# Spreading the live keys' counts ahead of the first clamped count, and moving four expert steps to the first group of scans

## What was changed

In the first window TensorE spreads the live keys' counts before it does the first clamped count and its expert step, not after them. The experts' steps ahead of the first count become 5 in place of 9, and ACT takes 4 in place of 0 ahead of the exponentials of the first group; TensorE does its share of these four after the last clamped count, since it takes `sum(EXPERTS_SCANNING) + EXPERTS_CHAINED` steps there.

```diff
-EXPERTS_FIRST, EXPERTS_COUNTING, EXPERTS_SCANNING = 9, 1, (0, 4, 4, 4)
+EXPERTS_FIRST, EXPERTS_COUNTING, EXPERTS_SCANNING = 5, 1, (4, 4, 4, 4)
 EXPERTS_CHAINED = 2
...
             def window(i, first=False):
                 pe.wait_ge(S("onehots2"), every(i, 1, 1))
                 count(0, SW, 2).then_inc(S("counted2"), 1)
-                if first:
-                    clamped_turn(0)
 
                 pe.wait_ge(S("hist_ready"), every(i, 1, 1))
                 spread(hist64, 0, lows[:, 0, :], ident1)
                 spread(hist64, 64, lows[:, 1, :], tri1)
                 spread(hist64, 96, ones, ones).then_inc(S("cum_out"), 1)
                 if first:
+                    clamped_turn(0)
                     clamped_rest()
```

## The program it belongs to

```python
src = jnp.concatenate([edge_index[0], loops])
dst = jnp.concatenate([edge_index[1], loops])
e = jax.nn.leaky_relu(a_src[src] + a_dst[dst], negative_slope=0.2)
e_max = jax.ops.segment_max(e, dst, num_segments=M)
ee = jnp.exp(e - e_max[dst])
denom = jax.ops.segment_sum(ee, dst, num_segments=M)
alpha = ee / (denom[dst] + 1e-16)
msg = h[src] * alpha[:, :, None]
agg = jax.ops.segment_sum(msg, dst, num_segments=M).reshape(M, HEADS * NUM_EXPERTS) + b_gat
scores = _layernorm(agg, ln_gamma, ln_beta).reshape(M, HEADS, NUM_EXPERTS).mean(1)
topk_s, topk_i = jax.lax.top_k(scores, TOP_K)
w = jax.nn.softmax(topk_s, axis=-1)
for ei in range(NUM_EXPERTS):
    g = jnp.where(topk_i == ei, w, 0.0).sum(-1)
    hh = jax.nn.gelu(x @ W1[ei] + b1[ei], approximate=False)
    out = out + g[..., None] * (hh @ W2[ei] + b2[ei])
```

## The kernel as it stood

| | |
|---|---|
| median of 3 runs | 685.51 us (684.87 to 686.72) |
| the profiled execution's own time | 685.45 us |
| its span in the trace | 683.5 us |
| PE matmul busy | 466.0 us (68%) |
| DVE busy | 509.3 us (75%) |
| POOL busy | 283.5 us (41%) |
| ACT busy | 183.7 us (27%) |

### Its profile

One profiled execution on the slowest core, in us unless ns is written; L12 is line 12 of the kernel. 1 busy time (PEld: TensorE's weight loads), 2 busy tenths in 40 slices (PEclk: granted clock), 3 DMA queues, 4 the chain that ended last, 5 costly groups with the idle time before them and its releaser, 6 DMA issues.

```text
span 683.5 us, 7671 instructions
## 1 busy us (share of the span) xinstructions
PE 466.0 (68%) x2343; PEld 331.4 (48%) x2343; DVE 509.3 (75%) x1993; ACT 183.7 (27%) x322; POOL 283.5 (41%) x260
## 2 busy tenths in 40 slices
PE   3365767738578674758859999269999969965000
PEld 3144445525365554535646566147766736634000
DVE  1689999999886888889768900799773176973797
ACT  2740321414333151514302200000000033442144
POOL 4432051240401300010004777778887777338720
PEclk9995665956767797956655555555555555555555
DMA  7100002000000000000001000000000021102011
GB/s 223 50 1 8 1 4 70 1 8 4 7 6 1 12 1 3 1 3 1 4 14 31 9 9 8 9 5 3 2 5 8 10 52 38 32 14 32 12 33 31
DMA packets 28996, 13.11 MB, mean 19 GB/s; under 512 B 22938, under 2 KB 26889, under 8 KB 28562
## 3 DMA queue, kind: packets, MB, share of 16 engines
q1 hardware_dynamic: 21586, 9.65, 5.2%
q0 software_dynamic: 7360, 2.89, 3.4%
HBM read 8.17 MB, written 5.02 MB: 19 GB/s over the span
## 4 chain that ended last, share of the span: by engine, by line
DVE 50%; PE 38%; ACT 4%; POOL 3%; issue 3%; DMA 1%; DVEq 0%; ACTq 0%; SPq 0%; POOLq 0%
PE ps L886 16%; PE ps L911 8%; PE ps L900 7%; DVE h L1179 4%; DVE nv L1177 3%; POOL stat L482 3%; DVE ck L1232 3%; DVE key_a L1037 3%; PE ps L792 3%; DVE key_a L1038 2%; DVE ck L1233 2%; DVE arena L1354 2%; DVE arena L1168 2%; DVE key_b L1037 2%; DVE key_b L1038 2%
## 5 line engine op out<-in xcount | busy, mean ns | idle before, releaser
L530 POOL DMA_INDIRECT arena<-d_tab,si x132 | 128.8, 976 | 48.6 <-issue 40.0
L482 POOL TENSOR_TENSOR stat<-stat,half 128x4 f32<-128x4 f32 x24 | 32.1, 1340 | 272.0 <-DVE stat L1138 272.0
L792 PE MATMUL ps<-y_exp,arena 128*128 128x65 f32 x512 | 89.1, 347 | 60.2 <-DVE nv L1177 60.2
L886 PE MATMUL ps<-arena 128*128 128x128 bf16 x450 | 113.3, 432 | 18.0 <-DVE arena L1354 18.0
L792 PEld LDWEIGHTS ps<-y_exp,arena 128*128 128x128 f32 x512 | 86.5, 263 | 72.1 <-issue 68.9
L886 PEld LDWEIGHTS ps<-arena 128*128 128x128 bf16 x450 | 78.1, 174 | 55.0 <-DVE arena L1354 18.1
L571 ACT ACTIVATE arena<-ps 128x512 f32<-128x512 f32 (+2 forms) x65 | 36.7, 572 | 140.7 <-PE ps L900 93.8
L900 PE MATMUL ps<-arena,w_hid 65*128 65x512 f32 x64 | 58.7, 1080 | 5.3 <-ACT arena L571 5.3
L911 PEld LDWEIGHTS ps<-w_outp,arena 128*128 128x128 f32 x256 | 55.5, 331 | 13.8 <-ACT arena L571 13.6
L911 PE MATMUL ps<-w_outp,arena 128*128 128x64 f32 x256 | 56.6, 421 | 4.1 <-ACT arena L571 4.1
L638 ACT ACTIVATE arena<-ps 128x1024 f32<-128x1024 f32 x32 | 32.8, 1024 | 91.0 <-PE ps L859 90.6
(11 more groups left out here) (285 smaller groups left out, 705.1 us busy)
## 6 DMA issues: line engine op xcount, KB each, us to landing
arena<-d_tab,si POOLq DMA_INDIRECT x132, 2.3
arena<-in_src SPq DMA_DIRECT2D x1, 1024.0 KB, 6.5
arena<-in_dst SPq DMA_DIRECT2D x1, 1024.0 KB, 8.7
d_blocks<-key_a SPq DMA_DIRECT2D x1, 1024.0 KB, 4.5
d_seg<-arena SPq DMA_DIRECT2D x2, 480.0 KB, 2.6
out<-h SPq DMA_DIRECT2D x2, 320.0 KB, 2.6
arena<-in_h_q,q_idx POOLq DMA_INDIRECT x32, 2.8
d_ad<-a_dst,i_start POOLq DMA_INDIRECT x32, 2.1
```

What stands on the lines that cost most here:

```text
L482: pool.tensor_tensor(stat[:, 2, :], stat[:, 1, :], half[:, 0:TG], ALU.pow).then_inc(S("rstd_ready"), 1)
L530: pool.indirect_dma_start(out=rows[:, f, :], out_offset=None, in_=d_tab, in_offset=bass.IndirectOffsetOnAxis(si[:, f:f + 1], 0))\
L792: last = pe.matmul(ps[:, 2 + m, j * (D + 1):(j + 1) * (D + 1)], att[:, b % 2, j, m, :], vals[:, b % 4, h, :], start=True, stop=True)
L886: ins = pe.matmul(ps[:, bank_, 0:P], lo[:, f::n], hi[:, f::n], start=first and f == 0, stop=last and f == n - 1)
```

## Measured

New time over old: 0.9938, so faster.

| | before | changed |
|---|---|---|
| median of 20 runs | 685.81 us | 684.4 us |
| lowest to highest | 684.87 to 695.55 us | 676.26 to 702.89 us |
| the profiled execution's own time | 685.45 us | 682.37 us |
| its span in the trace | 683.5 us | 680.5 us |

The ratio is 0.9938, 95% interval 0.9916 to 0.996: 0.6% faster, some 4 us. It is taken over the runs within 1.5% of each kernel's fastest, which leaves out seven runs of the changed kernel (687.4 to 702.9 us) and one of the kernel before (695.55 us). Over all 20 runs the medians are only 1.4 us apart, and the means 0.7 us (686.9 and 686.2). Eleven runs of the changed kernel lie under the fastest of the kernel before and seven lie above 687 us: it scatters far more, and the experiments come back to that.

The account below looks back on a forecast made before the run. TensorE was taken to bound the kernel from about 390 to 547 us, POOL's last row gather to cap the gain: 685.5 - 7.2 = 678.3 us. Predicted 678.5 us, 8 in 10 between 674.5 and 682.5; faster 0.88.

Parts of the forecast that it names:

- the 7.2 us that were expected: End of the kernel: last group could start at 591.4 (last gather landed) in place of 598.6, so the end moves 7.2 us.
- the new order would bring the counts forward by some 31 us: First window: spreads end about 33 us earlier, second clamped count starts near 418 not 449.4, counts end 31 us earlier.
- the four moved expert steps would cost DVE about 9 us at the first group: Ahead of ACT's first exponentials: moved steps take some 15 us, DVE waits about 9; first two groups still end earlier.
- the gain would stop at the last row gather: End of POOL's queue: POOL gathers without a pause, so most of the counts' 31 us can't be kept.
- the term for that last gather: Last row gather: issued at 588.2, takes 0.95, lands about 2.3 us later, at 591.4, whatever the counts do.
- the landing time of 2.3 us: Last row gather: time to landing, counted after its 0.95 us, giving 591.4.
- The last group's own 6.4 us: Last group: its own time to its old end at 605.2; it and all behind it just shift.
- The strongest way to a slower kernel: DVE's scans beside the gathers stretch them by over 8 us; last rows land after 600, time 687 us; slower 0.04.
- a queue slowed by DVE's earlier work: POOL's queue: slowed by DVE's earlier work, it gives less than the 7.2 us; no size given.

## Afterwards

### Why the forecast had the direction and the mechanism right, and the size wrong

The main cause: TensorE's counts came 33.6 us earlier, but the end of the kernel then met POOL's queue of 132 row gathers and 32 scatters. After the change the kernel's time is the end of that queue plus a tail of 86 to 87 us behind it, and the queue is not of fixed length, since DVE's work holds single instructions of it. In the changed kernel's trace it took 230.7 us where it had taken 223.7, and of the 7.2 us that were expected the two profiled executions kept 3.1. The ratio was 0.9938 (0.9916 to 0.996), some 681.6 us where 678.5 was forecast, inside the stated range of 674.5 to 682.5. That is in part luck: the forecast took the queue as fixed, and it varied from 223.3 to 235.5 us over three traces with the new order and without gaps. Of all 20 runs eight lie inside the range and twelve above it, and their plain median is 684.4.

- That TensorE bounded the stretch before, and that the new order would bring the counts forward by some 31 us, was right: TensorE's 18.0 us of waiting ahead of the second clamped count went to nothing, that count started at 415.7 in place of 449.4, and the last spreads of counts over the nodes began at 513.1 in place of 546.7, 33.6 us earlier.
- That the four moved expert steps would cost DVE about 9 us at the first group, and cost the kernel nothing, was right in the traces: DVE waited 8.3 us there, and afterwards 13.9 and 5.9 us for gathers. With the new order alone and the steps left in place, the profiled execution ended just as long after its last gather (86.3 us against 86.4).
- That the gain would stop at the last row gather was right and is the main finding. Of seven changed or partly undone kernels, the six with the new order all ended 86.3 to 87.4 us after it. With short gaps put into DVE's trains of one-hots the changed kernel took 676.7 us, steady to 3 us, and cutting four scatters from the queue of that kernel, and nothing else, took it to 668.9 (on another chip; by the ratios to the kernel before on each, 0.9864 and 0.9753). The same gaps in the kernel before made its queue 11.4 us shorter and left its time at 686.3 against 686.5 us.
- The step that failed is the term for that last gather: it was taken to be issued at 588.2, "whatever the counts do", and landed at 591.4, which gave 7.2 us. It was issued at 593.2, and the last group began at 595.5 and not at 591.4. The sum of the misses: the queue began 2.0 us earlier in that execution, took 7.0 us longer, and the landing time of 2.3 us, which counts from the start of the gather, had been added to its end, 0.95 us too late: 591.4 - 2.0 + 7.0 - 0.95 = 595.5. (The last group's own 6.4 us are 6.6 by its rows; they only shift.)
- Why the queue took 7.0 us longer. One part was brought in by the change: DVE's 4.42 us addition of the output bias used to run after the last gather, at 594, and now runs at 585, where it holds one gather for 4.15 us in place of 0.95, so 3.2 us. Another varies from execution to execution: some of the gathers and scatters beside DVE's trains of one-hots are held, most of them until the train ends. All instructions beside trains lost 16.4 us in the changed kernel's trace, 15.5 of it in four of them, and 13.9 in the kernel before, 12 of it in three held scatters (5.86, 7.27 and 1.82 us): 2.5 us more. The remaining 1.3 us were lost beside DVE's scans. The trains were there before the change too, but TensorE's counts ended later than the queue, so that 7 us of it cost nothing. The change did not bring the holds; it took away what hid them.
- That explains the scatter, as far as it was tried: with a gap after every 16 one-hots the changed kernel ran 676.2 to 679.1 us, where it runs 676.3 to 702.9 without. In the four kernels with gaps (22 runs) no kernel's runs lay more than 5.1 us apart; in the three with the new order and without gaps they lay 19 to 29 us apart. That the longest runs are the ones with the longest holds is inferred; the only long run seen in a trace, 689.7 us of the changed kernel without its first bias addition, had a scatter held for 13.1 us.
- The strongest way to a slower kernel that the forecast named, DVE's scans stretching the gathers by over 8 us to a time of 687 us, is not what the trace shows: the gathers behind the last train, the held one at the bias addition apart, lost 3.4 us in place of 2.1. Seven of 20 runs passed 687 us all the same; the trace of none of them was taken.
- The forecast had named a queue slowed by DVE's earlier work as the way to a smaller gain, but had put no price on it. Rows of the kernel before held one: its own three long scatters ended with a train of one-hots. With those 12 us counted as something that varies, the range would have had to be wider and to reach above the old time, since an engine that comes to set the end brings its scatter along.

The Trainium skill ("SBUF — State Buffer", Who interferes with whom) says that DVE in its two-port modes and GpSimd take a shared pair of ports as an exclusive lock, so that descriptors for a DMA issued from GpSimd can't be written meanwhile. The changed kernel's trace agrees for the held gathers beside the one-hots, 7.93 us in place of 0.95, ending with the train; in which mode the one-hots ran, no trace shows. The Trainium skill speaks there of one instruction at a time; here a gather was held over a whole train of 64 instructions, and once over two trains. The same section of the Trainium skill also infers that a two-input tensor_tensor leaves descriptor writing alone, but says that with both inputs in SBUF it contends with GpSimd's reads. The bias addition is such an instruction and the gather's row numbers lie in SBUF: the gather beside it took 4.15 to 4.16 us in the four traces that have the addition there, and the gathers in the last 15 us of the queue at most 1.48 us in the two without it. So for an indirect gather the inference is not enough; whether it was the reading of the row numbers that was held, no run here shows.

What stays open: by what rule a gather gets through a train or not (four trains of the changed kernel's trace, from 361.8 to 392.2 us, held none), and what the four moved expert steps are worth by themselves, beyond the two traces.

### What to carry to other kernels

When a change frees a stretch, ask which engine's end comes next, and look at that queue's own worst instructions before taking its last one as a fixed wall: what it lost to others was hidden as long as something else was later, and becomes the kernel's time and its scatter. Look also at which work of the freed engine now lands beside that queue; here one 4.42 us DVE instruction moved in front of the last gathers and cost 3.2 of the 7.2 us. A long back-to-back train of short DVE instructions beside gathers from GpSimd deserves gaps, which cost nothing measurable in the kernel before (0.9986) and brought the changed one from 0.9938 to 0.9864.

### What the runs showed of the hardware

- An indirect DMA issued by POOL took 0.95 us alone and up to 13.09 us beside back-to-back one-hots of DVE of 0.11 us each; with a wait after every 16 of them, at most 1.97 us over four traces.
- An fp32 addition of 128x4096 with both inputs in SBUF (4.42 us) made a gather beside it take 4.15 to 4.16 us in place of 0.95, in each of the four traces with that addition beside the row gathers.
- The holds beside the one-hots vary: the queue took 223.3, 230.7 and 235.5 us in the three traces with the new order and without gaps, and the shortest of them still had the hold by the bias addition.
